# A graph layer's gather loop: one wait on landed gathers kept at every second block only

**Profile.** How to read it: one execution, slowest core, us unless ns; L and a number is a source line. 1 busy time by engine, 2 the same in 40 slices (tenths; PEclk the granted TensorE clock), 3 DMA queues, 4 the chain that set the end, 5 groups by cost and what they waited for, 6 DMA issues and landing times.

```text
span 4468.0 us, 44808 instructions
## 1 busy us (share of the span) xinstructions
PE 3771.8 (84%) x14718; PEld 2535.0 (57%) x14719; DVE 710.5 (16%) x1345; ACT 985.5 (22%) x1329; POOL 3083.4 (69%) x3228
## 2 busy tenths in 40 slices
PE   0799998888888888888888888888888888888889
PEld 0566665555555555555555555555555555555576
DVE  3411111111111111111111111111111111111121
ACT  2222222222222222222222222222222222222212
POOL 5776776666766776676666677666676666676674
DMA  3222221111111111111111111111111111111112
GB/s 117 49 52 53 53 53 48 50 47 49 50 48 48 48 51 46 49 48 50 48 48 49 48 49 48 49 50 48 48 50 49 48 49 49 48 48 49 49 38 61
DMA packets 223534, 227.45 MB, mean 51 GB/s; under 512 B 118279, under 2 KB 118408, under 8 KB 223091
## 3 DMA queue, kind: packets, MB, share of 16 engines
q0 software_dynamic: 103136, 105.82, 10.5%
q1 hardware_dynamic: 119802, 117.75, 9.2%
q10 hardware_dynamic: 520, 3.20, 0.2%
HBM read 220.11 MB, written 6.40 MB: 51 GB/s over the span
## 4 chain that ended last, share of the span: by engine, by line
POOL 44%; issue 23%; DMA 21%; PE 10%; SPq 1%; POOLq 1%; DVE 1%; ACT 0%; DVEq 0%; ACTq 0%
POOL rows L329 44%; DMA rows<-h_rows,idx 19%; DMA rows_i<-in_dst_rows 2%; PE ps_sa L433 2%; PE ps_sb L433 2%; PE ps_wb L442 1%; PE ps_wa L442 1%; PE ps_h0a L418 1%; PE ps_h0b L418 1%; PE ps_h1a L424 1%; PE ps_h1b L424 1%; SPq L226 1%; PE ps_h1a L471 0%; PE ps_h1b L471 0%; POOLq L324 0%
## 5 line engine op out<-in xcount | busy, mean ns | idle before, releaser
L329 POOL DMA_INDIRECT rows<-h_rows,idx x3175 | 3032.4, 955 | 1307.4 <-issue 873.3
L433 PE MATMUL ps_sa<-w_last,act_in 97*128 97x64 f32 x3232 | 731.7, 421 | 69.0 <-DVE w_last L632 69.0
L433 PEld LDWEIGHTS ps_sa<-w_last,act_in 97*128 97x128 f32 x3232 | 714.1, 333 | 70.6 <-DVE w_last L632 70.6
L433 PE MATMUL ps_sb<-w_last,act_in 97*128 97x64 f32 x3216 | 728.1, 421 | 0.0
L433 PEld LDWEIGHTS ps_sb<-w_last,act_in 97*128 97x128 f32 x3216 | 710.7, 333 | 1.5 <-issue 1.5
L442 PEld LDWEIGHTS ps_wb<-ln_sq,msg 128*65 128x65 f32 x3216 | 368.8, 229 | 594.9 <-DVE msg L606 547.7
L442 PEld LDWEIGHTS ps_wa<-ln_sq,msg 128*65 128x65 f32 x3230 | 370.3, 229 | 578.6 <-DVE msg L606 532.0
L442 PE MATMUL ps_wb<-ln_sq,msg 128*65 128x64 f32 x3216 | 406.0, 319 | 281.4 <-DVE msg L606 281.4
L378 ACT ACTIVATE act_in<-ps_h1a,wp 64x512 f32<-64x512 f32 x404 | 275.7, 682 | 1641.9 <-PE ps_h1a L424 1636.8
L442 PE MATMUL ps_wa<-ln_sq,msg 128*65 128x64 f32 x3230 | 407.8, 319 | 265.9 <-DVE msg L606 265.9
L378 ACT ACTIVATE act_in<-ps_h1b,wp 64x512 f32<-64x512 f32 x402 | 274.4, 682 | 1529.3 <-PE ps_h1b L424 1524.3
(11 more groups left out here) (63 smaller groups left out, 712.4 us busy)
## 6 DMA issues: line engine op xcount, KB each, us to landing
pair<-in_edges SPq DMA_DIRECT2D x403, 128.0 KB, 2.5
act_in<-in_edges SPq DMA_DIRECT2D x403, 128.0 KB
rows<-h_rows,idx POOLq DMA_INDIRECT x3175, 2.4
xs<-in_x SPq DMA_DIRECT2D x4, 781.2 KB
h_rows<-ln_d ACTq DMA_DIRECT2D x4, 781.2 KB
dst_i<-in_dst SPq DMA_DIRECT2D x1, 1612.0 KB, 10.9
idx<-in_src SPq DMA_DIRECT2D x50, 32.0 KB, 2.2
out<-ln_d SPq DMA_DIRECT2D x1, 1530.0 KB
```

The costliest lines, as they stand in the source:

```text
L329: pool.indirect_dma_start(rows[:, slot, t, :], None, table, bass.IndirectOffsetOnAxis(ap=idx[:, part, at, t:t + 1], axis=0),).then_inc(gat ...
L433: mm = pe.matmul(ps_s[s % 2][:, t * D:(t + 1) * D], act_in[:, s % IN_RING, g, j * P:(j + 1) * P], w_last[:, :], start=(t == 0), stop=(t == ...
```

**Starting point.**

| | before |
|---|---|
| time, median of three runs | 4474.37 us (4468.24 to 4476.86) |
| the profiled execution's own time, and its span | 4469.91 us, 4468.0 us |
| PE (TensorE) busy | 3771.8 us, 84% |
| POOL (GpSimd) busy, all of it gathers | 3083.4 us, 69% |
| DVE (VectorE) busy, ACT (ScalarE) busy | 710.5 us, 985.5 us |
| gathers that POOL issues between 2000 and 3000 us | 737, PE busy 850.5 us |
| gathers (L329) | 3175 from `h_rows`, 944 ns median, 955 ns mean, first at 91.2 us, last at 4426.6 us |
| a gather, from issue to landing | 2.2 / 2.4 / 9.8 us (min / median / max) |
| DMA queue of the gathers | 10.5% of 16 engines' span |
| multiplications (L606) that waited for PE, not for gathers, start at | 199.57, 208.75, 217.93 us |
| the chain that ended last, from 4310.81 us to the end | PE work, but for 2.76 us and some short pieces |

**Task.**

```python
h = relu(layernorm(x))                      # x: 12500 x 64
h0 = pe_val @ W0 + b0                       # pe_val: 412500 x 32
t = gelu(h0) @ W1 + b1
t = gelu(t) @ W2 + b2
score = (h0 + t) @ W3 + b3                  # 412500 x 64
msg = h[src] * score
sums = segment_sum(msg, dst); cnt = segment_sum(1, dst)
out = x + (sums / max(cnt, 1)) @ Wo + bo
```

**Patch.** The wait of block b on the seven counted gathers of block b - 1 is issued only where the static block number `s`, which has the parity of b, is even. At odd blocks GpSimd goes from the eighth gather of block b - 1 straight to the first of block b. All else is as before.

```diff
@@ -319,7 +319,7 @@
                 if at == 0:
                     pool.wait_ge(idx_in[part], uses(b, IDX_GROUP * IDX_GROUPS) * 16)
 
-                if s > 0:
+                if s > 0 and s % 2 == 0:
 
                     pool.wait_ge(gathered[(s - 1) % G_RING],
                                  uses(b - 1, G_RING) * 16 * PACED)
```

**Outcome.** Run time went down by 1.3%.

The changed kernel takes 4416.5 us in the median of six runs (4400.6 to 4419.32), the kernel before 4471.22 us (4468.24 to 4476.86). The ratio is 0.9871, with a 95% interval of 0.9856 to 0.9887. That is 54.7 us faster, half of the forecast 109 us, and outside the stated range.

A forecast was written before the change was run, and what follows sets the result against it. GpSimd was taken to bound the kernel from its first gathers to about 4311 us. 190 x (0.83 - 0.28) = 105 us plus some 4 us in the first blocks gave 4474 - 109 = 4365 us, range 4315 to 4408.

The forecast's parts named there:

- GpSimd bounds the kernel up to the projection near 4311 us: From its first gathers to about 4311 us GpSimd sets the pace: 10.85 us a block against TensorE's 9.18.
- A dropped wait is worth 0.83 us: At a block's head, waits average 1.13 us, 0.83 over the usual 0.30; about 190 dropped save at most 158 us.
- The third gather of an unwaited block starts under the one-hot: In unwaited blocks the third gather begins 0.42 us before the one-hot ends, giving back some 0.28 us a block.
- Nothing piles up: In GpSimd's gather queue, landings take 2.4 us against 1.25 between gathers: about two under way, no queue building up.
- The sum, 190 x (0.83 - 0.28) us: Over the steady stretch's roughly 190 unwaited blocks, saved wait less one-hot delay comes to 105 us.
- 4 us more in the first blocks: In the first blocks, where two dropped waits were longer, some 4 us more are saved.
- The way to the other side: Multiplications also delay gathers by some 0.6 us, collisions reach waited blocks: near 4495 us; slower by over 0.2%, chance 0.08.

**Why the prediction was wrong: the wait that was kept got longer.**

The time was forecast at 4365 us (4315 to 4408), 109 us under the kernel before; it came out at 4416.5 us, 54.7 us under it.

**The main cause.** A dropped wait moves the gathers of its block 0.6 us earlier against the other transfers. The seventh of its eight gathers, on whose landing the next block still waits, mostly started 0.3 to 0.5 us behind the issue of SyncE's 128 KB load of `pair`, the edge input of a later block. Now, in 110 of 166 such blocks between 700 and 4290 us, it starts 0.1 to 0.2 us ahead of it, and where it does, it landed in 2.9 to 3.1 us in the stretch read, against 2.4 to 2.6 us before. The waits that were kept grew from 1.13 to 1.50 us in the mean. With that load issued some 7 us earlier, and all else as in the changed kernel, they were back at 1.09 us and the kernel took 4313.0 us instead of 4416.5. With the early load in both, dropping every second wait brings 123.6 us (4436.6 to 4313.0) and not 54.7, which is a little more than the 109 us forecast; a pair of blocks then gains 0.54 us, where 0.55 was forecast.

Point by point:

- *GpSimd bounds the kernel up to the projection near 4311 us.* Right. The changed kernel still has 57% of its chain in the gathers, and each cut in GpSimd's time per block came out in the end: 21.75 us a pair of blocks before, 21.57 after, 21.01 with the early load.
- *A dropped wait is worth 0.83 us.* Right, and a little low: the idle time ahead of the blocks without a wait fell by 0.88 us, from 1.19 to 0.31.
- *The third gather of an unwaited block starts under the one-hot and costs some 0.28 us.* Right in mechanism and near in size: the third gather was longer in 165 of 166 such blocks, by 0.26 us. The delay follows what is left of the one-hot: with about 0.3, 0.4 and 0.5 us of it left, gathers of the changed kernel took 1.13, 1.21 and 1.29 us in the mean (300 to 4300 us). But blocks before the change had 0.05 us of such delays as well, so the change added 0.21. Without the one-hots the changed kernel took 4343.0 us, 73.5 us less. The Trainium skill bears on it: "SBUF — State Buffer", section "Who interferes with whom", says that VectorE's `tensor_tensor`, with both inputs in SBUF, contends with GpSimd's reads and that an instruction with at most one SBUF input, outside the 2-port modes, does not. The trace agrees on both sides. The section infers, however, that a `tensor_tensor` leaves the making of descriptors alone; here it lengthened the gathers, and the measurement decides. The one-hot reads `dst_i` and `iota`, both in SBUF, and a gather that began under it took 1.16 us; the multiplication reads one input from PSUM, and a gather that began under it took 0.94 us.
- *Nothing piles up, since a landing takes 2.4 us and gathers are 1.25 us apart.* Right: with no wait at all the kernel took 4204.0 us, its gathers still took 944 ns and 2.4 us to land in the median.
- *The sum, 190 x (0.83 - 0.28) us.* This is the step that failed: it put the change of the kept waits at nothing. They measured +0.39 us each, and there were +0.09 us of collisions of the second gather with the one-hot, because the late resumption pushes that gather under it. Over 190 pairs of blocks the two are 91 us. So a pair of blocks won 0.88 - 0.21 - 0.39 - 0.09 = 0.19 us (0.18 measured), not 0.55.
- *4 us more in the first blocks.* It was 8.3 us by block 12.
- *The way to the other side, gathers held up by multiplications as well.* It did not happen: gathers that began under a multiplication took 0.94 us. Collisions did reach the blocks that keep the wait, but with the one-hot, at 0.09 us a block.

The rows to foresee it were in the trace of the kernel before. The last gather of a block started at 2012.40 us, and the next load of `pair` was issued at 2021.57 us, 9.17 us later. Its moment hangs on that gather's landing and not on the wait: the load waits for TensorE, TensorE for the multiplication, and the multiplication for the landing (in the changed kernel it is 9.16 us too, from 2025.61 to 2034.77). With the wait, the next block's seventh gather starts 2.10 + 6 x 1.25 = 9.60 us after that last gather, 0.43 us behind the load. Without it, that is 1.25 + 6 x 1.25 + 0.26 = 9.01 us, 0.16 us ahead of the load, and the changed kernel's timeline shows 0.17. What this would cost was not to be read there in full, but the direction was: the closer ahead of the gather the load stood, the longer the wait (from gather to next block 3.32 us at 0.5 us ahead, 3.44 us at 0.3, 3.51 us at 0.2).

Why the landing is later beside the load is an inference. The Trainium skill, "DMA: Bandwidth & Descriptors", section "Queues, rings and completion order", says that each DMA engine takes turns between the queues that have work for it, a packet at a time. The traces agree as far as they go: gathers and loads are on two queues (q0 and q1) that are each reckoned over the same 16 engines, both were only some 10% busy, and a landing took some 0.6 us longer with a load issued just behind the gather. They do not show which packets stood ahead of which.

**What to carry to other kernels.**

- Where a wait is thinned out, look at the one that stays: it may wait for a transfer that now starts at another moment, so set the new start beside the issue times of the other queues' transfers, not only the saved wait beside the engine's busy time.
- A queue at 10% busy can still lengthen a wait by a third (1.13 to 1.50 us here), when its 128 KB transfer is issued just behind the one transfer that is waited for. Here 0.1 to 0.5 us behind cost some 0.5 us more from gather to next block than 0.5 us ahead. A load whose condition is met early is worth issuing early: here this brought 103.5 us, nearly twice what the thinned wait had brought without it.
- Of VectorE's instructions near a GpSimd gather, sort those that start ahead of it by where their inputs lie: here one with both in SBUF lengthened the gather, one with an input in PSUM did not. Only these two instructions were seen beside gathers.

**What the runs showed of the hardware beyond that.**

The clock in the records is not the pace of TensorE in all of these traces. These are the windows (length, then busy us and instructions of PE, PEld, DVE, ACT, POOL, then the granted clock, DMA share, GB/s) of the kernel before, and its matmuls of L433 from 200 to 230 us (busy us, mean ns of one):

```profile
200.00:230.00 30.00, 30.00 (x112) 19.02 (x110) 5.64 (x12) 8.77 (x12) 21.05 (x23) 1.00 0.24 61
2000.00:3000.00 1000.00, 850.49 (x3313) 567.81 (x3312) 140.72 (x276) 218.29 (x299) 697.44 (x737) 1.00 0.19 49
...
L433 PE MATMUL ps_sb<-w_last,act_in 97*128 97x64 f32 x32 | 7.2, 421 | 0.0
```

and of the changed kernel:

```profile
150.00:200.00 50.00, 48.86 (x351) 33.04 (x351) 22.09 (x32) 22.15 (x31) 38.64 (x34) 1.00 0.28 73
200.00:230.00 30.00, 30.00 (x234) 20.90 (x233) 9.13 (x19) 15.82 (x22) 21.43 (x23) 1.00 0.32 82
2000.00:3000.00 1000.00, 857.53 (x3333) 571.27 (x3333) 141.93 (x279) 220.50 (x302) 717.81 (x744) 0.50 0.20 49
...
L433 PE MATMUL ps_sb<-w_last,act_in 97*128 97x64 f32 x50 | 6.2, 275 | 0.0
```

From 2000 to 3000 us a matmul of L433 took 421 ns in both, at a recorded 1.00 (2.4 GHz) before and 0.50 (1.2 GHz) after. From 200 to 230 us, after TensorE had been busy for 48.86 of the 50 us before, the same matmul took 275 ns in the changed kernel at a recorded 1.00, and 421 ns in the kernel before, at 1.00 too. So the record of 1.00 in the trace before does not tell its pace; the durations do. Whole executions agree: with no wait at all four of them took 4207.1 and 4206.3 us at a recorded 1.00, and 4201.7 and 4201.3 us at 0.53. The pace mattered little here, since the gathers bounded the kernel: from 621.85 us on in the kernel before, and from 239.59 us on in the changed one, up to the projection near the end, the multiplications waited for gathers and no longer for TensorE, and over the whole span GpSimd waited only 0.6 and 1.2 us for a multiplication.
